# The second phase of a conditioned transformer layer takes two batches per step, with gate and unit products 512 columns wide

**Profiler page.** One profiled execution on the slowest core, in us unless ns is written; L12 is line 12 of the kernel. 1 busy time (PEld: TensorE's weight loads), 2 busy tenths in 40 slices (PEclk: granted clock), 3 DMA queues, 4 the chain that ended last, 5 costly groups with the idle time before them and its releaser, 6 DMA issues.

```text
span 619.9 us, 14934 instructions
## 1 busy us (share of the span) xinstructions
PE 596.9 (96%) x5542; PEld 516.8 (83%) x5542; DVE 441.4 (71%) x808; ACT 341.3 (55%) x720; POOL 301.9 (49%) x371
## 2 busy tenths in 40 slices
PE   8789999999999999999989999999999999999994
PEld 8666777777777777777657999999999999999993
DVE  7556778878777878777863577667666766776764
ACT  2316776677776677767664444444444444444441
POOL 7222144343434334424310566777667766777743
PEclk9858999999999999999999999999999999999998
DMA  6948876777877767786401010111111111011110
GB/s 164 257 136 228 230 216 211 189 206 194 247 209 198 200 207 186 226 218 179 112 10 63 3 32 23 34 42 42 42 42 42 42 42 41 19 25 42 44 43 34
DMA packets 39659, 73.11 MB, mean 118 GB/s; under 512 B 4648, under 2 KB 17576, under 8 KB 39624
## 3 DMA queue, kind: packets, MB, share of 16 engines
q1 hardware_dynamic: 39624, 72.64, 41.6%
HBM read 42.60 MB, written 29.43 MB: 116 GB/s over the span
## 4 chain that ended last, share of the span: by engine, by line
PE 89%; DMA 3%; DVE 3%; issue 1%; SPq 1%; POOL 1%; ACT 1%; DVEq 0%; POOLq 0%; ACTq 0%
PE g L803 23%; PE mx L803 14%; PE st L803 14%; PE pv L1032 10%; PE st L1016 8%; PE pv L803 7%; PE mx L974 6%; PE g L858 2%; PE g L838 2%; DVE neg_max L664 2%; DMA qs<-nmt 1%; PE g L917 1%; DMA ks<-qk_scratch 1%; PE pv L853 1%; PE g L828 1%
## 5 line engine op out<-in xcount | busy, mean ns | idle before, releaser
L664 DVE TENSOR_REDUCE neg_max<-mx 128x4 f32<-128x1024 f32 x128 | 156.4, 1222 | 55.1 <-PE mx L974 54.6
L517 ACT ACTIVATE prob<-st 128x1024 f32<-128x1024 f32 x124 | 127.2, 1026 | 81.6 <-PE st L1016 78.2
L449 POOL TENSOR_TENSOR qs<-prob,qs 128x256 fp32r<-128x256 f32 x128 | 105.1, 826 | 83.1 <-ACT qs L589 82.7
L589 ACT ACTIVATE qs<-prob 128x256 fp32r<-128x256 f32 x128 | 53.2, 416 | 126.0 <-DVE prob L745 125.9
L803 PE MATMUL st<-xn,w_ffn 128*128 128x256 f32 x768 | 100.9, 281 | 0.0
L803 PE MATMUL mx<-xn,w_ffn 128*128 128x256 f32 x768 | 99.9, 279 | 0.0
L803 PEld LDWEIGHTS mx<-xn,w_ffn 128*128 128x128 f32 x768 | 93.8, 188 | 0.4 <-issue 0.4
L803 PEld LDWEIGHTS st<-xn,w_ffn 128*128 128x128 f32 x768 | 93.7, 188 | 0.0
L1032 PE MATMUL pv<-prob,v 128*32 128x256 f32 x1024 | 68.5, 385 | 1.7 <-ACT pv_sb L524 1.7
L803 PE MATMUL pv<-w_ffn,qs 128*128 128x256 f32 x384 | 65.5, 278 | 1.0 <-POOL qs L449 1.0
L803 PE MATMUL g<-xn,w_attn 128*128 128x256 f32 x384 | 64.2, 309 | 0.9 <-POOL xn L398 0.9
(11 more groups left out here) (93 smaller groups left out, 882.1 us busy)
## 6 DMA issues: line engine op xcount, KB each, us to landing
qs<-qk_scratch SPq DMA_DIRECT2D x64, 192.0 KB, 4.4
ks<-qk_scratch SPq DMA_DIRECT2D x64, 192.0 KB, 5.1
qk_scratch<-qn SPq DMA_DIRECT2D x16, 512.0 KB, 2.8
qk_scratch<-kn SPq DMA_DIRECT2D x16, 512.0 KB, 5.5
crow<-cond_rows SPq DMA_DIRECT2D x16, 384.0 KB, 3.7
x_sb<-in_x SPq DMA_DIRECT2D x16, 256.0 KB, 5.3
qk_scratch<-qn SPq DMA_DIRECT2D x16, 256.0 KB, 3.5
qk_scratch<-kn SPq DMA_DIRECT2D x16, 256.0 KB, 6.1
```

Of the source, the lines that this page charges most:

```text
L449: gp.tensor_tensor(h_lo[:, j, :], h_full[:, j, :], plain(h_hi[:, j, :]), ALU.subtract).then_inc(hl_done[j], 1)
L517: sc.activation(prob[:, k:k + 2, :, :].rearrange("p k t q -> p (k t q)"), scores(u, i)[:].rearrange("p e n -> p (e n)"), ACT.Exp, scale=SC ...
L589: sc.activation(h_hi[:, j, :], h_full[:, j, :], ACT.Copy).then_inc(hh_done[j], 1)
L664: ve.reduce_max(neg_max[:, u // HS, :, 0, u % HS, :], mx[:].rearrange("p e (t k) -> p e t k", t=TT), AX.X, negate=True).then_inc(max_done[ ...
```

**Old kernel.**

| what | value |
|---|---|
| time, median of 3 runs | 620.52 us |
| the profiled execution: its own time, its span | 621.73 us, 619.9 us |
| PE busy over the span | 596.9 us (96%) |
| DVE, ACT, POOL busy over the span | 441.4, 341.3, 301.9 us |
| 500 to 520 us (one stretch of the second phase): PE, DVE, ACT, POOL busy | 20.00, 14.74, 9.07, 14.65 us |
| granted TensorE clock in that stretch | 1.00 (2.4 GHz) |
| 600 to 619.9 us (the end): PE busy, granted clock | 10.63 us, 0.85 |

**Computes.**

```python
a_alpha = (t @ attn_alpha_w.T)[:, None, :]
x = x + a_alpha * _attention(_ada_rmsnorm(x, t, attn_gamma_w, attn_beta_w), W_q, W_k, W_v, W_o)   # 16 heads of 16
f_alpha = (t @ ffn_alpha_w.T)[:, None, :]
x = x + f_alpha * _swiglu(_ada_rmsnorm(x, t, ffn_gamma_w, ffn_beta_w), gate_w, hidden_w, out_w, out_b)
# _ada_rmsnorm(x, t) = (t @ gamma_w.T) * rmsnorm(x) + t @ beta_w.T
# _swiglu(x) = silu(x @ gate_w.T) * (x @ hidden_w.T) @ out_w.T + out_b,  256 -> 1024 -> 256
out = (x - mean) * rsqrt(var + 1e-5) * weight + bias + tanh(t @ lin_w.T + lin_b)
out = out * weight + bias
```

**Modification.** A step s now takes batches 2s and 2s+1, and there are 8 steps in place of 16. The gate and unit matmuls have 512 columns, 256 of each batch; the output matmuls stay at 256 columns and run for both batches in turn. The ring of gate and unit results has two PSUM tiles (each of two banks) in place of four, and the tiles `h_full`, `h_hi` and `h_lo` go round rings of four. Tanh, both products, the high copy and the low subtraction of a tile work on 512 elements. A step norms the next two batches one after the other: transposes behind tile 1 and behind tile 5, with the scaled tokens of the first made by GpSimd behind its tile 0 and those of the second behind its tile 4. In the last step the low part of the last tile is made by VectorE, and the final outputs run batch by batch.

```diff
-EARLY_SLOTS = {0: (0,), 3: (1, 2), 5: (3,)}
-EARLY = 4
-FIRST_OUTPUTS = {4: (0,), 5: (1, 2), 6: (3, 4), 7: (5,)}
+EARLY_SLOTS = {0: (0,), 3: (1,)}
+EARLY = 2
+NP = B // 2
+FIRST_OUTPUTS = {2: (0,), 3: (1,), 4: (2,), 5: (3,), 6: (4,), 7: (5,)}
...
-        h_hi, h_lo = qs
-        h_full = prob[:, :, 0, :]
-        th, ug = prob[:, 0:4, 1, :], prob[:, 4:8, 1, :]
+        h_hi, h_lo = (qs[n][:].rearrange("p (j b) q -> p j (b q)", b=2) for n in range(2))
+        h_full = prob[:, 0:4].rearrange("p j t q -> p j (t q)")
+        th, ug = (prob[:, n:n + 2].rearrange("p j t q -> p j (t q)") for n in (4, 6))
         v_flat = [v[p][:].rearrange("p t h d -> p (t h d)") for p in range(2)]
-        xw = v_flat[0][:, 0:TT * D].rearrange("p (t d) -> p t d", t=TT)
-        res = v_flat[1].rearrange("p (c t d) -> p c t d", c=2, t=TT)
+        xw, res = (v_flat[n].rearrange("p (c t d) -> p c t d", c=2, t=TT) for n in range(2))
+        xp = [xn[:], ks[0][:].rearrange("p (b r k) q -> p b r k q", b=2, r=2)]
+        crows = [crow[:], plain(ks[1][:]).rearrange("p s q -> p (s q)")[:, 0:6 * D].rearrange("p (b n d) -> p b n d", b=2, n=3)]
...
-        gh = [mx[:, 0, :], mx[:, 1, :], st[:, 0, :], st[:, 1, :]]
+        gh = [mx, st]
...
+                step(s, s)
+            with eng.Fori(0, (NP - 4) // 2) as t:
                 for u in range(2):
                     step(t * 2 + (2 + u), u)
-            for b in range(B - 2, B + 1):
-                step(b, b % 2)
+            for s in range(NP - 2, NP + 1):
+                step(s, s % 2)
...
+                    if isinstance(s, int) and s == 1:
...
+                    sp.dma_start(crows[p], crow_dram[bass.ds(s * 2, 2), ALPHA2:SHIFT + 1].partition_broadcast(P)).then_inc(crow_in[p], 16)
+                if has_two(s - 1):
+                    for b in range(2):
+                        wait(sp, res_done if b else res0_done, s)
+                        apart(sp)
+                        sp.dma_start(a["out"][s * 2 - 2 + b].rearrange("(t p) d -> p t d", p=P), res[:, b, :, :]).then_inc(out_st[b], 16)
...
-            def ffn_step(b, p):
-                q = 1 - p
+            def ffn_step(s, p):
 
                 def low(j):
 
-                    wait(pool, hh_done[j], b + 1)
-                    gp.tensor_tensor(h_lo[:, j, :], h_full[:, j, :], plain(h_hi[:, j, :]), ALU.subtract).then_inc(hl_done[j], 1)
+                    wait(pool, hh_done[j], s + 1)
+                    gp.tensor_tensor(h_lo[:, j % 4, :], h_full[:, j % 4, :], plain(h_hi[:, j % 4, :]), ALU.subtract).then_inc(hl_done[j], 1)
+
+                def low_norm(b):
+
+                    n = s * 2 + (B + 2 + b)
+                    wait(pool, xn_hi, n + 1)
+                    gp.tensor_tensor(xp[1 - p][:, b, 1], xn_full[:], plain(xp[1 - p][:, b, 0]), ALU.subtract).then_inc(xn_ready, 1)
+
+                def add_bias(b):
+
+                    c = s * 2 + b
+                    if b == 0:
+                        wait_dma(pool, crow_in, s, p, 1)
+                        apart(pool)
+                    gp.tensor_tensor(x_sb[:, c, :, :], x_sb[:, c, :, :],
+                                     crows[p][:, b, 1:2, :].to_broadcast([P, TT, D]), ALU.add).then_inc(x2b_done, 1)
 
                 for j in range(HT):
-                    if has(b):
+                    if has_two(s) and not (isinstance(s, int) and s == NP - 1 and j == HT - 1):
                         low(j)
-                    if j == EARLY - 1 and isinstance(b, int) and b == 0:
+                    if j == EARLY - 1 and isinstance(s, int) and s == 0:
                         add_attention(B - 1)
-                    if j == 4 and has(b - 1):
-
-                        wait(pool, mv_done, b)
+                    if j == 0 and has_two(s + 1) and has_two(s):
+
+                        wait(pool, xt_ready, s * 2 + (B + 2))
+                        prepare(s * 2 + 2, s * 2 + (B + 2))
+                    if j == 2 and has_two(s - 1):
+
+                        wait(pool, mv_done, s)
                         apart(pool)
                         gp.tensor_scalar(vare[:], mv[:, :, 1], 1.0, LN_EPS, ALU.mult, ALU.add).then_inc(var_done, 1)
-                        wait(pool, var_done, b)
+                        wait(pool, var_done, s)
                         gp.tensor_tensor(rstd3[:], vare[:], half[:], ALU.pow).then_inc(rstd3_done, 1)
-                    if j == 3 and late(b + 1):
-                        low_part(q, b + (B + 1))
-                if has(b + 2):
-
-                    wait(pool, xt_ready, b + (B + 2))
-                    prepare(b + 2, b + (B + 2))
-                if has(b):
-
-                    wait_dma(pool, crow_in, b, p, 1)
-                    apart(pool)
-                    gp.tensor_tensor(x_sb[:, b, :, :], x_sb[:, b, :, :],
-                                     crow[:, p, 1:2, :].to_broadcast([P, TT, D]), ALU.add).then_inc(x2b_done, 1)
+                    if j == 3 and has_two(s + 1) and has_two(s):
+                        low_norm(0)
+                    if j == 4 and has_two(s + 1) and has_two(s):
+
+                        wait(pool, xt_ready, s * 2 + (B + 3))
+                        prepare(s * 2 + 3, s * 2 + (B + 3))
+                    if j == 6 and has_two(s + 1) and has_two(s):
+                        low_norm(1)
+                if has_two(s):
+                    add_bias(0)
+                    add_bias(1)
 
...
-            def ffn_step(b, p):
-                q = 1 - p
+            def ffn_step(s, p):
 
                 def high(j):
 
-                    wait(act, h_done[j], b + 1)
-                    sc.activation(h_hi[:, j, :], h_full[:, j, :], ACT.Copy).then_inc(hh_done[j], 1)
+                    wait(act, h_done[j], s + 1)
+                    sc.activation(h_hi[:, j % 4, :], h_full[:, j % 4, :], ACT.Copy).then_inc(hh_done[j], 1)
+
+                def norm(b):
+
+                    n = s * 2 + (B + 2 + b)
+                    normed(t2, 2, s * 2 + (2 + b), n)
+                    wait(act, xn_full_ready, n + 1)
+                    sc.activation(xp[1 - p][:, b, 0], xn_full[:], ACT.Copy).then_inc(xn_hi, 1)
 
                 for j in range(HT):
-                    if has(b):
-                        burst = isinstance(b, int) and b == 0 and j < EARLY
+                    if has_two(s):
+                        burst = isinstance(s, int) and s == 0 and j < EARLY
                         if j >= 1 and not burst:
                             high(j - 1)
-                        wait(act, gh_ready[j], b + (B + 1))
-                        sc.activation(th[:, j % 4, :], gh[j % 4][:, 0:L], ACT.Tanh, scale=0.5).then_inc(tanh_done[j], 1)
+                        wait(act, gh_ready[j], s + (B + 1))
+                        sc.activation(th[:, j % 2, :], gh[j % 2][:, 0, :], ACT.Tanh, scale=0.5).then_inc(tanh_done[j], 1)
                         if j >= 1 and burst:
                             high(j - 1)
-                    if j == 3 and late(b + 1):
-                        normed(t2, 2, b + 1, b + (B + 1))
-                        wait(act, xn_full_ready, b + (B + 2))
-                        sc.activation(xn[:, q, 0, :, :], xn_full[:], ACT.Copy).then_inc(xn_hi, 1)
-                if has(b):
+                    if has_two(s) and has_two(s + 1):
+                        if j == 0:
+                            squares(s * 2 + 2, s * 2 + (B + 2))
+                        if j == 2:
+                            norm(0)
+                        if j == 3:
+                            squares(s * 2 + 3, s * 2 + (B + 3))
+                        if j == 6:
+                            norm(1)
+                if has_two(s):
                     high(HT - 1)
-                if has(b + 2):
-
-                    wait(act, x2_ready, b + 4)
-                    squares(b + 2, b + (B + 2))
...
@@ -734,59 +764,70 @@
 
             phase1(dve, step)
 
-            def ffn_step(b, p):
+            def ffn_step(s, p):
                 q = 1 - p
                 for j in range(HT):
-                    if has(b):
-
-                        wait(dve, tanh_done[j], b + (B + 1))
-                        ve.scalar_tensor_tensor(ug[:, j % 4, :], th[:, j % 4, :], 1.0, gh[j % 4][:, 0:L], ALU.add, ALU.mult).then_inc(ug_done[j], 1)
-                        wait(dve, ug_done[j], b + (B + 1))
-                        ve.tensor_tensor(h_full[:, j, :], ug[:, j % 4, :], gh[j % 4][:, L:2 * L], ALU.mult).then_inc(h_done[j], 1)
-                    if j == EARLY - 1 and isinstance(b, int) and b == 0:
+                    if has_two(s):
+
+                        wait(dve, tanh_done[j], s + (B + 1))
+                        ve.scalar_tensor_tensor(ug[:, j % 2, :], th[:, j % 2, :], 1.0, gh[j % 2][:, 0, :], ALU.add, ALU.mult).then_inc(ug_done[j], 1)
+                        wait(dve, ug_done[j], s + (B + 1))
+                        ve.tensor_tensor(h_full[:, j % 4, :], ug[:, j % 2, :], gh[j % 2][:, 1, :], ALU.mult).then_inc(h_done[j], 1)
```

(200 more changed lines are left out.)

**Effect.** The edit cost 4.2% of the run time.

The changed kernel takes 647.61 us (median of 4 runs, 646.87 to 647.9) against 620.62 us before in the same session: a ratio of 1.0418, 95% interval 1.0387 to 1.0448. The prediction was 630 us with a range of 621 to 637, slower at 0.80: the direction came out, the size did not. The profiled execution spans 645.6 us, before 619.9.

The account below looks back on a forecast made before the run. The prediction took TensorE to bound the second phase before the change, and expected new waits for GpSimd's tokens. It summed 620.5 + 11.5 - 0.9 + 2 to 633 us, put the likeliest at 630, range 621 to 637, slower at 0.80.

Parts of the forecast that it names:

- the summed 633 us: Whole kernel: 620.5 before, + 11.5 for seven steps, - 0.9 for the last step, + 2 for the end.
- The wait behind tiles 1 and 5: Second phase, each step: scaled tokens allow transposes at 9.3 us, TensorE arrives at 8.2 and waits 1.1 us, behind both tiles.
- A wait of 0.4 us at the next step's first tile: Second phase: the next step's first tile waits some 0.4 us for the second batch's low part, queued behind tile 6.
- A wide matmul saves 10 ns, 7.5 us in all: Gate and unit matmuls: 22 cycles paid per matmul, so 512 columns take about 223 ns; 768 of them save 7.5 us.
- A pair of batches, 36.0 us: Second phase: 33.4 us of TensorE work instead of 34.3, but with waits about 36 us, 1.7 more than before.
- the 11.5 of the sum: Second phase: pairs taking 1.7 us more than before, in seven steps, add 11.5 us.
- The entry: Start of the second phase: the prediction's sum has no term for it.
- The end: Last tanh to the end: 16 us instead of 11.8, 2 of them moved output matmuls; +2 us.
- The way to a faster kernel: GpSimd's chain hands over a microsecond earlier at each transpose, waits vanish, 7.5 us stay: about 615 us; faster 0.14.
- The final rounding: Whole kernel: 633 us lowered to a likeliest 630, since the estimated hand-offs may be long.

**Why the prediction was right in direction and wrong in size.**

The main cause of the slowdown is one order on GpSimd. In each step but the last it made the next two batches' scaled tokens (about 2.3 us for each batch) behind the low parts of tiles 0 and 4, and these low parts wait for a chain of 512-wide operations on ScalarE and VectorE. TensorE came to the transposes of the tokens, which stand in front of all its further work, too early 14 times: by 3.93 us the first time, by about 1.1 us at the other 13. With only this order turned round, the kernel took 629.74 us instead of 647.61, so 17.9 of the 27.0 us lost are this order's (the ratio to the kernel before falls from 1.0418 to 1.0155). By the traces, the middle of the second phase fell from 281.4 to 266.1 us, 15.3 us, and the entry by 3.0. Of the 15.3 us, 1.1 are one tile that had run at a low clock behind the first wait; the rest is 1.1 us for each of 13 waits.

The prediction had these waits, at the right size but for the first. What failed are two terms of its sum: a saving of 7.5 us by wider matmuls, where there was none, and the entry to the second phase, which it put at nothing and which cost 6.25 us and another 1.1 just behind it. Together they are about as much as the 14.6 us between the summed 633 us and the measured 647.6.

- *The wait behind tiles 1 and 5.* The prediction summed 9.3 us from the start of a step to the tokens and 8.2 to TensorE's arrival at their transposes, a wait of 1.1 us each time. In a step that starts at 412.23 us the trace shows TensorE's outputs ending at 420.71 and the transposes starting at 421.79: 8.5 and 9.6 us, a wait of 1.08. This step was right, by adding durations of the kernel before along the program order of each engine. The Trainium skill, "PSUM — Partial Sum Buffer", section "Engine vs sequencer instructions", says that the queues of ScalarE, VectorE and GpSimd are strictly first in, first out. The trace agrees: the token work, whose squares were done at 416.68 us, started at 419.44, behind the low part in its queue.
- *A wait of 0.4 us at the next step's first tile, for the second batch's low part.* It did not occur: that low part is done at 412.13 us, and the tile starts at 412.23, right where the output matmuls end.
- *A wide matmul saves 10 ns, 7.5 us in all.* This is the first step that failed. The prediction took the cycles beyond one per column (116 ns are 278 cycles for 256 columns) for a fixed cost of each matmul, with nothing in the trace to tell that from a cost per column. Twelve 512-column matmuls take 2.80 us, 233 ns each, as much as two of 256 columns; with each split in two, the kernel took 645.79 us against 647.61, intervals overlapping. The Trainium skill, "TensorE: Matmul & The Clock Gate", section "Wait — 56ns, not 53.3ns?", gives N / 2.4 GHz plus 2.5 ns, 215.7 ns for 512 columns; with these operands the trace shows 233 ns, and the measurement decides.
- *A pair of batches, 36.0 us.* It took 36.92. Its work alone, read with the order on GpSimd turned round, is 34.68 us, where the prediction had 33.4 and the kernel before takes 34.26. The 0.42 us above the kernel before show in TensorE's starts from 365 to 585 us: output matmuls follow each other after 117.8 ns in the mean, before after 115.3; a wide matmul takes 236 ns in the mean, two narrow ones before 2 x 117.1. Why is not shown. It was luck that these 0.42 us and the 0.4 us of the wait that did not occur cancel. Seven times 1.7 us is 11.9, not the 11.5 of the sum; that changes little.
- *The entry.* The prediction took it as unchanged. This is the second step that failed. From the last attention step to the third wide tile it lost 6.25 us (12.76 to 19.01). TensorE met the last attention output's low part 1.4 us early, since four tiles that could be laid behind two waits were now two; it met the first tokens 3.9 us early; and behind that idle time the granted clock averaged 0.66 over 4.3 us, so the transposes took 0.76 us instead of 0.42. The tile behind them, already counted to the middle, took 3.99 us instead of 2.88. With the order on GpSimd turned round, 3.0 us of the 6.25 came back, and the tile ran at a granted clock of 1.00. With the two early tiles moved to later slots as well, behind the chains of VectorE and ScalarE that TensorE waits for there, another 2.2 came back.
- *The end.* The prediction had 16 us from the last tanh to the end, in place of 11.8, of which 2 are output matmuls that only move there: +2 in all. It measured 16.4, and 18 output matmuls (2.1 us) moved there from the middle, so +2.5 in all. This was right.
- *The way to a faster kernel.* If the waits vanished, 615 us were to come out. 13 of the 14 vanished with the order turned round, and 629.74 us came out, as there was no saving by width to keep, a pair's work was 0.42 us longer, and part of the entry's loss and the longer end stayed.
- *The final rounding.* The summed 633 us were lowered to 630 for the case that the hand-offs in the chain were put too long; they were not: from the end of tile 0's matmuls at 415.09 us to the end of its low part at 419.35 it is 4.26 us, and the prediction had 4.3.

What stays of the distance with the order turned round and the early tiles moved, 626.98 against 620.42 us: by the traces, 4.6 us at the end, 1.0 at the entry, 0.4 in the middle, where the 18 output matmuls moved to the end hide that a pair takes longer. No run took the longer end apart; it is read from the traces alone.

**What to carry to other kernels.**

Before operations are widened to save instructions, look for a row that separates a cost per instruction from a cost per column; without one, the saving may be zero, and here it was. Wider tiles lengthen the chains through in-order queues, here to 4.26 us behind a tile: walk each engine's program order and ask what stands ahead of the work that the bottleneck engine waits for. Work that is ready and wanted early (here the tokens) goes ahead of work that is wanted late (the low part of a tile that is used two tiles later). The entry and the end of a pipeline need a sum of their own when its grain doubles.

**What the runs showed of the hardware.**

With operands in the rounded f32 type and a weight load before each matmul, TensorE at a granted clock of 1.00 took about 0.456 ns per column: 233 ns for 512 columns (12 in 2.80 us) and 114 or 118 ns for 256 (24 in 2.73 or 2.83 us). That is 1.09 cycles per column at 2.4 GHz, and no fixed part could be seen. After 3.93 us of waiting, with 1.07 us of work in 5 us, the granted clock of the next 4.3 us averaged 0.66 and a tile took 3.99 us in place of 2.88; after 1.26 us of waiting at the same place, in the kernel with the order on GpSimd turned round, the tile took 2.89 us at 1.00.
